# The last token stage of an attention and expert kernel in another order

## What was changed

Three groups instead of two are normalised by VectorE, with one joint inverse root for the three; VectorE also makes the first copy of a transposed group. The division of group 5 moves from GpSimd to VectorE, and those of groups 2 to 4 stand earlier. Projections 0 to 2 move to the heads 61 and 62, and turns, logits and ranks of groups 0 to 2 between the parts of head 63 and of the last weighted sum. VectorE's common turns are replaced by a list of turns, most of which hold one group. ScalarE asks for the deviation of group 3 before it copies the last weighted sums.

```diff
-LEAD = 2
+LEAD = 3
...
             def between(at, p):
+                if (at, p) == (N - 3, 3):
+                    project(0)
                 if (at, p) == (N - 2, 0):
-                    project(0)
-                if (at, p) == (N - 2, 2):
                     project(1)
+                if (at, p) == (N - 2, 1):
+                    project(2)
                 if (at, p) == (N - 1, 0):
                     turn(0)
                 if (at, p) == (N - 1, 1):
-                    project(2)
+                    use(0)
+                    turn(1)
                 if (at, p) == (N - 1, 2):
-                    use(0)
+                    rank(0)
                 if (at, p) == (N - 1, 3):
-                    turn(1)
+                    use(1)
+                if (at, p) == (N, 0):
+                    turn(2)
+                if (at, p) == (N, 1):
+                    rank(1)
+                    project(3)
+                if (at, p) == (N, 2):
+                    use(2)
...
             steps(pe, step, -2, N + 1)
-            for t in range(0, groups):
-                if is_group(t + 1) and t + 1 >= LEAD:
-                    turn(t + 1)
-                if t == 3:
-                    spread(groups - 2)
-                    spread(groups - 1)
-                if is_group(t + 3):
-                    project(t + 3)
-                if is_group(t + 1):
-                    use(t + 1)
-                rank(t)
+            rank(2)
+            project(4)
+            turn(3)
+            use(3)
+            project(5)
+            rank(3)
+            turn(4)
+            use(4)
+            spread(6)
+            spread(7)
+            rank(4)
+            turn(5)
+            use(5)
+            project(6)
+            rank(5)
+            project(7)
+            turn(6)
+            use(6)
+            turn(7)
+            rank(6)
+            use(7)
+            rank(7)
...
+            steps(dve, step, -2, N - 2)
+            new_x(0)
+            step(N - 2, 2, N - 2, 0)
+            dve.drain()
+            statistics(0)
+            for n in range(1, LEAD):
+                new_x(n)
+                dve.drain()
+                statistics(n)
+            dve.drain()
+            for n in range(LEAD):
+                moments(n)
+            dve.drain()
+            for n in range(LEAD):
+                variance(n)
+            dve.drain()
+            inverse_roots()
+            normalise(0)
+            normalise(1)
+            dve.wait_ge(s_tp, 1)
+            nc.vector.tensor_copy(xT[:, 0, :], psT).then_inc(s_xT, 1)
+            normalise(2)
+            turn_of(choose=0)
+            turn_of(place=0)
+            turn_of(choose=1)
+            turn_of(place=1)
+            turn_of(fresh=3)
+            divide_last(5)
+            turn_of(choose=2)
+            turn_of(place=2, fresh=4)
+            turn_of(choose=3, fresh=5)
+            turn_of(place=3)
+            turn_of(choose=4)
+            reciprocals(3)
+            turn_of(place=4)
+            divide_last(6)
+            divide_last(7)
+            turn_of(choose=5)
+            turn_of(place=5, fresh=6)
+            turn_of(fresh=7)
+            turn_of(choose=6)
+            turn_of(place=6, choose=7)
+            turn_of(place=7)
             plan_tiles(nc, dve, g, plan)
...
-                if (at, p) == (N - 1, 1):
-                    turned(0)
+                if (at, p) == (N - 1, 2):
+                    turned(1)
                 if (at, p) == (N, 3):
-                    turned(1)
+                    turned(2)
                     nc.scalar.activation(warm[:], g.const[0:1, 0:1], ACT.Sqrt)
+                    deviation(LEAD)
...
+                    if at == N - 2:
+                        divide(2)
                     for h in range(2):
...
-                if (at, h) == (N - 2, 1):
-                    divide(2)
+                if (at, h) == (N - 2, 0):
+                    divide(3)
                 if (at, h) == (N - 1, 0):
-                    divide(3)
-                if (at, h) == (N - 1, 1):
                     divide(4)
...
             steps(pool, step, -1, 64)
-            divide(5)
```

More of the change, by code:

```diff
@@ L838, in phase_attention_last @@
         aT, xT = m.sb("aT", [P, 2, HALF]), m.sb("xT_last", [P, 2, HALF])
[L839 to L842, removed]
+        stats, mv = m.sb("stats_last", [P, 4, 4, 6]), m.sb("mv_last", [P, 4, 4, 2])
+        var, std, rstd, less = (m.sb(f"{n}_last", [P, 4, 4]) for n in ("var", "std", "rstd", "less"))
+        half_var, root = m.sb("half_var", [P, LEAD, 4]), m.sb("root", [P, LEAD, 4])
+        bits = m.sb("bits", [P, LEAD, 4], I32)
         logit, eq, row = (m.sb(f"{n}_last", [P, 2, 4, E]) for n in ("logit", "eq", "row"))
@@ L1042, in project @@
             def project(n):
-                if n < groups - 2:
+                if n < groups - 3:
                     pe.wait_ge(s_aT, n + 1)
                 else:
-                    pe.wait_ge(s_aT_last, n - (groups - 2) + 1)
+                    pe.wait_ge(s_aT_last, n - (groups - 3) + 1)
                 if n == 0:
@@ L1167, in divide_last @@
             def divide_last(n):
-                if n % 2 == 0:
-                    dve.wait_ge(g.s_num_in[B - 1], 16)
+                b, c = n // 2, slice(n % 2 * HALF, (n % 2 + 1) * HALF)
+                dve.wait_ge(g.s_num_in[b], 16)
                 dve.wait_ge(s_o, n - 1)
-                dve.wait_ge(s_spread, n % 2 + 1)
-                nc.vector.tensor_tensor(aT[:, n % 2, :], g.num[:, (B - 1) % 2, n % 2 * HALF:(n % 2 + 1) * HALF],
-                                        psD[n % 2][:], ALU.mult).then_inc(s_aT_last, 1)
+                if b < B - 1:
+                    dve.wait_ge(g.s_each[b], 16)
+                    each = g.each[:, b % 2, c]
+                else:
+                    dve.wait_ge(s_spread, n % 2 + 1)
+                    each = psD[n % 2][:]
+                nc.vector.tensor_tensor(aT[:, n % 2, :], g.num[:, b % 2, c], each, ALU.mult)\
+                    .then_inc(s_aT_last, 1)
             def new_x(n):
@@ L1181, in normalise @@
             def normalise(n):
-                s = n % 2
+                s = n % 4
                 for j in range(4):
@@ L1187, in normalise, with inverse_roots @@
                 last.then_inc(s_xn, 1)
-            def inverse_root(s):
-                nc.vector.tensor_scalar(bits[:], var[:, s, :].bitcast(I32), 1, None, ALU.logical_shift_right)
-                nc.vector.tensor_scalar(half_var[:], var[:, s, :], -0.5, None, ALU.mult)
+            def inverse_roots():
+                first, of = rstd[:, 0:LEAD, :], var[:, 0:LEAD, :]
+                nc.vector.tensor_scalar(bits[:], of.bitcast(I32), 1, None, ALU.logical_shift_right)
+                nc.vector.tensor_scalar(half_var[:], of, -0.5, None, ALU.mult)
                 dve.drain()
-                nc.vector.tensor_scalar(rstd[:, s, :].bitcast(I32), bits[:], -1.0, float(0x5f3759df),
+                nc.vector.tensor_scalar(first.bitcast(I32), bits[:], -1.0, float(0x5f3759df),
                                         ALU.mult, ALU.add)
@@ L1198, in inverse_root @@
                     dve.drain()
-                    nc.vector.tensor_tensor(root[:], rstd[:, s, :], rstd[:, s, :], ALU.mult)
+                    nc.vector.tensor_tensor(root[:], first, first, ALU.mult)
                     dve.drain()
@@ L1202, in inverse_root, with statistics, moments, variance @@
                     dve.drain()
-                    nc.vector.scalar_tensor_tensor(out=rstd[:, s, :], in0=root[:], scalar=1.5,
-                                                   in1=rstd[:, s, :], op0=ALU.add, op1=ALU.mult)
+                    nc.vector.scalar_tensor_tensor(out=first, in0=root[:], scalar=1.5,
+                                                   in1=first, op0=ALU.add, op1=ALU.mult)
                 dve.drain()
-            steps(dve, step, -2, N - 1)
             iota = g.const[:, C_IOTA:C_IOTA + E].unsqueeze(1).to_broadcast([P, 4, E])
[L1210 to L1218, removed]
+            def statistics(n):
+                for j in range(4):
+                    nc.vector.bn_stats(stats[:, n % 4, j, :], xt[:, 4 * n + j, :])
+            def moments(n):
+                for j in range(4):
+                    nc.vector.bn_aggr(mv[:, n % 4, j, :], stats[:, n % 4, j, :])
+            def variance(n):
+                nc.vector.tensor_scalar(var[:, n % 4, :], mv[:, n % 4, :, 1], LN_EPS, None, ALU.add)\
+                    .then_inc(s_var, 1)
+            def turn_of(choose=None, place=None, fresh=None):
+                if choose is not None:
+                    s, o = choose % 2, (choose + 1) % 2
+                    dve.wait_ge(s_used, choose + 1)
                     nc.vector.tensor_tensor(
@@ L1221, in _ @@
                         g.br[:].unsqueeze(1).to_broadcast([P, 4, E]), ALU.add)
-                dve.drain()
-                if choose:
+                    dve.drain()
```

(58 more changed lines are left out.)

## What the kernel has to compute

```python
def _L0_attn_ref(x, w_qkv, w_proj, b_proj):        # B, L, D, H = 4, 1024, 128, 16
    ...
    attn = jax.nn.softmax(attn, axis=-1)
    out = jnp.einsum('bhij,bhjd->bhid', attn, v)
    out = jnp.transpose(out, (0, 2, 1, 3)).reshape(B, L, D)
    return out @ w_proj + b_proj
def _L0_ffn_ref(x, router_w, router_b, w1, b1, w2, b2):
    logits = jnp.einsum('bsd,de->bse', x, router_w) + router_b
    top1 = jnp.argmax(jax.nn.softmax(logits, axis=-1), axis=-1)
    out = jnp.zeros_like(x)
    for i in range(E):                              # E = 8
        h = jnp.einsum('bsd,df->bsf', x, w1[i]) + b1[i]
        a, g = jnp.split(h, 2, axis=-1)
        y = jnp.einsum('bsh,hd->bsd', a * jax.nn.sigmoid(g), w2[i]) + b2[i]
        out = out + jnp.where((top1 == i)[..., None], y, 0.0)
    return out
x = L0_attn_x
x = x + 0.5 * _L0_ffn_ref(_layernorm(x), ...)
x = x + _L0_attn_ref(_layernorm(x), ...)
x = x + 0.5 * _L0_ffn_ref(_layernorm(x), ...)
```

## Baseline

| | before |
|---|---|
| median of 3 runs | 1080.44 us (1079.85 to 1081.12) |
| profiled execution | 1080.62 us, span 1078.8 us |
| PE busy | 972.3 us (90%) |
| DVE busy | 911.5 us (84%) |
| ACT busy | 727.2 us (67%) |
| POOL busy | 368.2 us (34%) |
| mean granted PE clock | 0.961 |

### One profiled run, no edit

One profiled execution on the slowest core, in us unless ns is written; L12 is line 12 of the kernel. 1 busy time (PEld: TensorE's weight loads), 2 busy tenths in 40 slices (PEclk: granted clock), 3 DMA queues, 4 the chain that ended last, 5 costly groups with the idle time before them and its releaser, 6 DMA issues. The chain is left out here.

```text
span 1078.8 us, 36156 instructions
## 1 busy us (share of the span) xinstructions
PE 972.3 (90%) x11666; PEld 543.7 (50%) x11667; DVE 911.5 (84%) x1795; ACT 727.2 (67%) x1573; POOL 368.2 (34%) x481
## 2 busy tenths in 40 slices
PE   5569995968999999999999999999999998749998
PEld 4569995522333333333333333333333336649997
DVE  7758885679999999999999999999999987648886
ACT  1034442747888888888888888888888875224443
POOL 2724443212233233232232232232232244624343
PEclk9999998978999999999999999999999998669999
DMA  9722222772422222222222222222222443822221
GB/s 312 271 74 69 66 67 68 230 230 63 136 75 72 61 72 72 61 72 72 61 72 72 61 72 72 61 72 72 61 72 72 101 108 108 326 74 71 66 64 33
DMA packets 83933, 105.65 MB, mean 98 GB/s; under 512 B 15835, under 2 KB 67041, under 8 KB 83344
## 3 DMA queue, kind: packets, MB, share of 16 engines
q1 hardware_dynamic: 78320, 92.46, 29.1%
q0 software_dynamic: 5568, 12.63, 3.6%
HBM read 74.14 MB, written 35.50 MB: 102 GB/s over the span
## 5 line engine op out<-in xcount | busy, mean ns | idle before, releaser
L1159 DVE TENSOR_REDUCE nmax<-psS 128x1 f32<-128x1024 f32 x512 | 601.2, 1217 | 36.7 <-PE psS L1003 29.3
L1295 ACT ACTIVATE big<-psE 128x512 f32<-128x512 f32 x1024 | 553.4, 598 | 91.6 <-PE psE L988 88.9
L988 PE MATMUL psE<-qop,kop 122*32 122x512 bf16 x4096 | 317.4, 384 | 5.5 <-ACT big L1295 3.6
L1365 POOL TENSOR_TENSOR big<-big,const 128x512 f32<-128x512 f32 x128 | 162.8, 1272 | 441.6 <-ACT big L1295 441.6
L1023 PE MATMUL psV<-big,vst 128*9 128x256 f32 x4096 | 265.6, 379 | 1.3
L1003 PE MATMUL psS<-maxop 32*128 32x512 bf16 x1024 | 176.7, 392 | 22.0 <-DVE nmax L1159 13.6
L1023 PEld LDWEIGHTS psV<-big,vst 128*9 128x9 f32 x4096 | 101.8, 90 | 116.4 <-issue 12.7
L988 PEld LDWEIGHTS psE<-qop,kop 122*32 122x32 bf16 x4096 | 90.1, 95 | 131.1 <-ACT big L1295 59.4
L1003 PEld LDWEIGHTS psS<-maxop 32*128 32x128 bf16 x1024 | 48.1, 91 | 182.2 <-issue 107.7
L736 ACT ACTIVATE sigb<-psGb,w1sb 128x128 f32<-128x128 f32 x156 | 44.6, 369 | 61.5 <-PE psGb L648 61.5
L736 ACT ACTIVATE siga<-psGa,w1sa 128x128 f32<-128x128 f32 x156 | 44.6, 368 | 60.5 <-PE psGa L648 60.5
(11 more groups left out here) (190 smaller groups left out, 914.0 us busy)
## 6 DMA issues: line engine op xcount, KB each, us to landing
maxop<-qk_parts SPq DMA_DIRECT2D x256, 64.0 KB, 1.9
qop<-qk_parts SPq DMA_DIRECT2D x64, 144.0 KB
kop<-qk_parts SPq DMA_DIRECT2D x64, 144.0 KB
weighted_sums<-osum SPq DMA_DIRECT2D x64, 128.0 KB
qk_parts<-big SPq DMA_DIRECT2D x16, 384.0 KB, 3.2
xsa<-sorted_a SPq DMA_DIRECT2D x39, 128.5 KB, 2.1
xsb<-sorted_b SPq DMA_DIRECT2D x39, 128.5 KB, 2.0
w1a<-in_w SPq DMA_DIRECT2D x1, 4128.0 KB, 16.5
```

Source lines behind the costliest of these rows:

```text
L988: last = nc.tensor.matmul(psE[BANK[turn]][32 * c:32 * c + 32, :], kop[b][0:TROWS, lo:lo + 32], qop[b][0:TROWS, half * HALF:(half + 1) * HALF],
L1159: nc.vector.tensor_reduce(nmax[r % 2][:, qt:qt + 1], psS[n % 2][:], AX.XY, ALU.max, negate=True).then_inc(s_max, 1)
L1295: nc.scalar.activation(prob[r % 2][:, lo:lo + HALF], psE[BANK[16 * (r % NBUF) + n]][:], ACT.Exp).then_inc(s_exp, 1)
L1365: nc.gpsimd.tensor_tensor(dst, dst, diag[:, 4 * h:4 * h + 4, :], ALU.mult).then_inc(s_diag, 1)
```

## On the chip

The kernel now needs 1.3% more time.

| | before | after |
|---|---|---|
| median of 6 runs each | 1079.68 us (1079.25 to 1081.12) | 1093.82 us (1092.18 to 1095.79) |
| ratio to before | | 1.0129, 95% interval [1.0115, 1.0143] |
| span of the profiled execution | 1078.8 us | 1092.7 us |
| first scatter starts | 909.21 us | 904.82 us |
| GpSimd waits for positions behind the first scatter | 3.5 us | 23.9 us |

The change costs 14 us. The experts start 14.69 us later and the whole span is 13.9 us longer, so all of it lies ahead of the experts. Ahead of the changed work the profile after is only 1.04 us late, an offset of this execution (the same reduction of scores starts at 872.36 and at 873.40 us).

The account below looks back on a forecast made before the run. Bound: positions of all eight groups come from in-order VectorE. Group 7's move from 942.75 - 3 + 10 + 2 to about 951.8; scatters end near 957.5, 5 us later, experts after them: 1085.5 us expected, range 1075 to 1093.

Parts of the forecast that it names:

- the early start: GpSimd's first scatter, when the last head's masks are done: near 903 instead of 909.21 us, 6 us sooner.
- the last heads: TensorE's turn of group 0 waits inside the last head for joint roots of three groups, some 2 us later.
- 10 us for the turns standing one behind the other: VectorE's chains and a 1.15 us wait for ranks no longer overlap: 1.5 to 2.5 us more for each of five groups.
- the 3 us credited for the work taken ahead: On VectorE one choice and one placing are taken ahead, making positions of group 7 some 3 us earlier.
- The place of the last batch's reciprocals: On VectorE they stand behind the choice of group 4, and group 7 needs them; no size given.
- which positions set the end: Stage end: positions of group 7 at about 951.8 us, then four scatters (5.1 us) ending near 957.5 against 952.60.
- turns at 5 us a group: VectorE's turns run with nothing else between, GpSimd never starves after an early start: 1073 us; faster had chance 0.24.

## Review

### Why the prediction missed its range though its direction was right

The change made the kernel slower by 14 us, 1093.82 against 1079.68 us. It had been forecast as slower, at 1085.5 us with a range of 1075 to 1093.

**The main cause is the order in which VectorE and TensorE take up the steps of groups 2 to 7 behind the last head.** With VectorE's common turns (choice of one group, placing of the group before, statistics of two groups ahead) and the list of TensorE that goes with them put back, and everything else left as changed, the kernel took 1085.56 us, ratio 1.0042 to the kernel before instead of 1.0129. That takes back 8.3 of the 14 us by the medians, 9.4 by the ratios. With only the new list put into the kernel before, its last heads as they were, it took 1097.93 us, ratio 1.016. VectorE's busy time from the addition to x of group 3 to the positions of group 7 grew by 1.6 us only, its idle time by 12.4.

**Right: the early start.** It was held that GpSimd would start its 32 scatters near 903 instead of 909.21 us. It started at 904.82, right behind the mask of the last head as reckoned. All of it was given back: behind the first scatter the waits for positions grew from 3.5 to 23.9 us.

**Right in size, in part by luck: the last heads.** TensorE's transpose of group 0 would wait for the joint roots of three groups and cost some 2 us. The addition to x of group 3 starts 3.15 us later, 2.1 net of the 1.04 us by which the profile is late beforehand. But the wait for the roots is 1.27 us, and what else is in the 2.1 us was not traced.

**The step that failed: 10 us for the turns standing one behind the other.** It was reckoned as 1.5 to 2.5 us for each of five groups, from VectorE's own chains and one wait of 1.15 us for ranks. From the addition to x of group 3 to the positions of group 7 there are 13.9 us more. If the 3 us credited for the work taken ahead stand as reckoned (no run measured them), the term was 17 us and not 10. Three things were not priced:

1. TensorE's list, which the forecast did not reckon with. It ranks group n before it transposes group n+1, so the transpose waits for the choice of n; ScalarE's deviation of n+2 stands behind the copy of that transpose, and VectorE waits for it (2.78 us before the placing of group 3). In a kernel with the old common turns this order of TensorE alone took the time from 1085.56 to 1093.58 us. On the changed kernel, taking it back for three groups took it from 1093.82 to 1092.39 us, barely clear of the noise. The two amounts do not add. With common turns and transposes first the ratio to the kernel before is 1.0042; with TensorE's ranks first alone it is 1.0111, with VectorE's list alone (transposes of three groups first) 1.0103, with both 1.0129. So either of the two orders brings most of the loss by itself, and undoing one of them helps little.
2. The place of the last batch's reciprocals was named, with no price. The denominators lay ready 9.7 us before their reciprocals were made, and the spreading of these, put ahead of the ranks of group 4, made VectorE wait 4.14 us for the ranks. Moving the reciprocals and group 6 ahead was no remedy: with the placings of groups 3 to 5 left in turns of their own, and the projections of groups 6 and 7 put ahead of the logits of 4 and 5, the kernel took 1100.48 us, and the positions of groups 4 and 5 lay 12.3 us apart.
3. The placing of group 6 shared a turn with the choice of group 7 and waited for the logits of 7. Parted, the kernel took 1091.36 us, 2.5 us less by the medians and 3.8 by the ratios, part of which may not be this edit's.

**Also wrong: which positions set the end.** The sum put the positions of group 7 at 951.8 us, let four scatters follow them and had the last one end near 957.5, 5 us later than before. In fact the positions of group 6, at 957.14 us, came so late that eight scatters ran behind them without a hole, to 967.45 us. Of the 10 us between forecast and measured end, 8 lie in the positions of group 7 (959.83 us) and 2 in this.

**Did not happen: turns at 5 us a group.** The strongest case for a faster kernel had VectorE's turns run at 5 us a group, so that GpSimd never starves. The positions of groups 3 to 6 followed those of the group before by 10.1, 8.4, 6.4 and 12.4 us.

**The other suspect, the work inside the last heads.** Work put between the parts of the last heads makes the last weighted sum end 7.3 us later, and the denominators' transfer is issued at 920.55 instead of 909.72 us. In the changed kernel nothing waited for these data. In the kernel with the common turns put back the denominators and numerators were waited for, 2.29 and 2.60 us, and that kernel stayed 4.5 us, 0.42% [0.28, 0.56], above before. So the first part brought no net gain even with the good order behind it. How the 4.5 us divide between late data and the place chosen for the division was not measured.

TensorE's granted clock differs little. Over the whole stage, from 905 us to the experts, the mean granted clock is 0.62 both before and after. From the addition to x of group 3 to the positions of group 7 it is 0.66 before and 0.61 after; of the logit products of groups 3 to 7 there, those of three groups ran at half clock before (1.7 to 1.9 us each against 1.0) and those of four after. What that costs in all was not isolated.

Two in-order lists that hold each other are what the trace shows here: normalised rows of group 4 lay ready from 922.43 us while TensorE stood for the counts of group 3. The Trainium skill, in "TensorE: Matmul & The Clock Gate" (Step-by-step: what each phase is for), says that only weight loads are pulled ahead and that "The MATMULs themselves stay in program order"; by that rule, the rows agree, as the transposes of group 4 at 926.97 us came behind the ranks although nothing else held them. The same page (Architectural detail) calls the queues of ScalarE and VectorE strict first-in first-out; the deviation of group 5, ready to be computed at 925.29 and begun at 928.58 us behind the copy, agrees.

### What to carry to other kernels

Where several in-order engines pass groups to each other, write the lists of all of them side by side and look for the ring: which step of group n+1 stands behind a step that waits for group n. In this kernel a common turn that takes the placing of the group before, the choice of this one and the statistics of one ahead hid each wait behind the others' work. Taking the steps alone, with TensorE's order that went with it, added only 1.6 us to VectorE's work and doubled its idle time. An early start of the last engine is worth only what its supplier can then keep up, so count the supply interval before moving the start: with the common turns put back it was 3.9 to 4.4 us a group for groups 4 to 6, against 5.1 for four scatters; in the changed kernel it was 6.4 to 12.4 us for groups 3 to 6.

### What the runs showed that was not expected

- VectorE's small operations can stretch when GpSimd computes beside them: in the joint roots a multiplication of 128x12 values took 1.30 us at 889.58 against 0.17 for its like, while GpSimd's multiplication ran from 889.57 for 1.27 us. A comparison of 128x32 values took 1.22 us at 897.63 against 0.19 for its like, beside a GpSimd multiplication from 897.53 for 1.27 us. The multiplication of the roots lay inside the chain that TensorE's first transpose waited for (1.27 us at 893.11).
- With the clock at half, as in 920 to 930 us of the kernel after (granted 0.50, the 1.2 GHz level, TensorE busy 5.92 of 10 us), eight logit products took 1.88 us; at 1.00 they had taken 1.06 us at 903.46. The ring is thus dearer where the clock is at half, as it was for part of the time behind the heads.
- Admitting group 6 two turns earlier looked like pure gain and cost 6.7 us by the medians, 5.1 by the ratios.
